# Column groups for the line matmuls and a new order of the opening work in a similarity-softmax kernel

**Trace summary.** One profiled execution on the slowest core, in us unless ns is written; L12 is line 12 of the kernel. 1 busy time (PEld: TensorE's weight loads), 2 busy tenths in 40 slices (PEclk: granted clock), 3 DMA queues, 4 the chain that ended last, 5 costly groups with the idle time before them and its releaser, 6 DMA issues.

```text
span 2733.9 us, 60001 instructions
## 1 busy us (share of the span) xinstructions
PE 2680.9 (98%) x15798; PEld 2206.8 (81%) x15798; DVE 2127.5 (78%) x5415; ACT 2115.3 (77%) x4906; POOL 1873.3 (69%) x1236
## 2 busy tenths in 40 slices
PE   6999999999999999999999999999999999999996
PEld 4888888888888888888888888888888888888885
DVE  5887787778777777777877877787777877777775
ACT  6777777777777777777777777777777777777775
POOL 4776767767676676766767667676666766667675
PEclk8999999999999999999999999999999999999998
DMA  8667676666666767676676666766667666676764
GB/s 278 196 182 190 185 192 189 189 199 190 191 190 188 197 190 193 175 195 198 187 196 181 189 184 183 192 190 191 191 177 211 190 191 191 177 208 185 193 176 127
DMA packets 246172, 520.47 MB, mean 190 GB/s; under 512 B 40872, under 2 KB 175888, under 8 KB 245753
## 3 DMA queue, kind: packets, MB, share of 16 engines
q1 hardware_dynamic: 245033, 513.33, 67.2%
q10 hardware_dynamic: 720, 2.48, 0.2%
HBM read 512.18 MB, written 3.52 MB: 189 GB/s over the span
## 4 chain that ended last, share of the span: by engine, by line
PE 97%; issue 1%; DMA 1%; DVE 0%; POOL 0%; SPq 0%; ACT 0%; POOLq 0%; DVEq 0%; ACTq 0%
PE banks L802 93%; PE banks L777 4%; DMA raw_all<-L_conv_train_feats 0%; PE banks L815 0%; DMA rkd<-rk_rows 0%; POOL tsc_all L504 0%; SPq L233 0%; DVE lo_all L642 0%; POOL prods L521 0%; POOL terms L535 0%; ACT sq_all L381 0%; DVE banks L713 0%; DVE banks L631 0%; DVE lo_all L724 0%; SPq L237 0%
## 5 line engine op out<-in xcount | busy, mean ns | idle before, releaser
L666 DVE CUSTOM_DVE_ANT_0 banks<-banks,labb 121x484 f32<-121x484 f32 x1920 | 1270.3, 668 | 552.7 <-ACT banks L400 546.6
L400 ACT ACTIVATE banks<-banks 121x484 f32<-121x484 f32 x1920 | 1077.9, 561 | 573.3 <-PE banks L802 561.6
L802 PE MATMUL banks<-hi_all,te_hi 128*121 128x484 f32 x3840 | 1472.5, 383 | 10.3 <-DVE lo_all L724 9.4
L802 PE MATMUL banks<-lo_all,te_hi 128*121 128x484 f32 x3840 | 1466.2, 382 | 0.0
L802 PE MATMUL banks<-hi_all,te_lo 128*121 128x484 f32 x3840 | 1156.3, 382 | 2.0 <-issue 1.9
L498 POOL TENSOR_TENSOR sumsq<-sq_all 128x484 f32<-128x484 f32 x484 | 597.2, 1234 | 805.9 <-DVE lo_all L642 805.5
L504 POOL TENSOR_TENSOR tsc_all<-raw_all,rkb 128x968 f32<-128x968 f32 x483 | 1103.9, 2285 | 30.9 <-DMA rkb<-rkd 29.8
L802 PEld LDWEIGHTS banks<-hi_all,te_hi 128*121 128x121 f32 x3840 | 700.3, 182 | 164.0 <-issue 22.9
L802 PEld LDWEIGHTS banks<-hi_all,te_lo 128*121 128x121 f32 x3840 | 700.0, 182 | 147.7 <-issue 4.8
L802 PEld LDWEIGHTS banks<-lo_all,te_hi 128*121 128x121 f32 x3840 | 700.0, 182 | 140.3
L642 DVE TENSOR_TENSOR lo_all<-tsc_all,hi_all 128x968 fp32r<-128x968 f32 x481 | 624.9, 1299 | 0.6 <-ACT hi_all L388 0.6
(11 more groups left out here) (68 smaller groups left out, 462.4 us busy)
## 6 DMA issues: line engine op xcount, KB each, us to landing
raw_all<-L_conv_train_feats SPq DMA_DIRECT2D x495, 484.0 KB, 7.2
rkb<-rkd SPq DMA_DIRECT2D x485, 242.0 KB, 6.9
labb<-labd SPq DMA_DIRECT2D x482, 228.8 KB
te_both<-L_conv_test_feat SPq DMA_DIRECT2D x17, 484.0 KB, 8.9
te_both<-L_conv_train_labels SPq DMA_DIRECT2D x32, 226.9 KB, 3.7
rkd<-rk_rows SPq DMA_DIRECT2D x260, 2.8 KB
te_rkb<-rkd SPq DMA_DIRECT2D x17, 242.0 KB, 5.3
one<-quotd SPq DMA_DIRECT2D x68, 58.6 KB
```

What stands on the lines that cost most here:

```text
L400: act.activation(bank, bank, ACT.Exp, accum_out=column(den, par, s, t)).then_inc(exped, 1)
L666: dve.tensor_tensor_reduce(out=s_bank[(s * JT + t) % BANKS], in0=s_bank[(s * JT + t) % BANKS], in1=labb[s % LAB][:, :], scale=1.0, scalar=0.0,
L802: mm = pe.matmul(s_bank[(s * JT + t) % BANKS], te_part(te, par, c, t), part[:, c, :], start=(k == 0), stop=(k == 5))
```

**Starting point.**

| | before |
|---|---|
| median of 3 runs | 2737.48 us (2735.98 to 2738.38) |
| the profiled execution's own time | 2736.42 us |
| its span, first to last instruction | 2733.9 us |
| TensorE matmul (PE) busy | 2680.9 us, 98% of the span |
| VectorE (DVE), ScalarE (ACT), GpSimd (POOL) busy | 2127.5, 2115.3 and 1873.3 us |
| share of PE in the chain that ended last | 97%, of it the score matmuls (L802) 93%, the norm matmuls (L777) 4% |
| mean granted TensorE clock | 0.993 |

**Computes.**

```python
tr = tr / jnp.sqrt(jnp.einsum('bij,bij->bj', tr, tr))[:, None, :]
te = te / jnp.sqrt(jnp.einsum('bij,bij->bj', te, te))[:, None, :]
sim = jnp.einsum('bij,bik->bjk', te, tr)
sim = sim.reshape(nseq, p2, nmem, p2).transpose(2, 0, 1, 3)
labels_down = _bilinear(train_labels, (wf, hf)).reshape(nmem, nseq, p2)
p = jax.nn.softmax(softmax_temp * sim, axis=3)
pmt_down = jnp.einsum('mnij,mnj->mni', p, labels_down).reshape(nmem, nseq, wf, hf)
pmt = _bilinear(pmt_down, (wl, hl))          # 22x22 -> 88x88
mean = jnp.mean(pmt, axis=0, keepdims=True)
std = jnp.std(pmt, axis=0, ddof=1, keepdims=True)
certainty = jnp.exp(ALPHA / (1.0 + std ** 2) - ALPHA)
return certainty * mean + test_scores
```

**Change tried.** The three line matmuls of a sequence are each cut into three, of 32, 32 and 24 output partitions. The six matmuls of a score block come in another order: the four that read `hi` first, the two that read `lo` last, and TensorE's waits for the low parts move to the first matmul that reads them. In the opening the first six pairs are loaded ahead of everything but the test features, the labels behind the tenth pair and in rows of 704 B where they were rows of 352 B. Pairs 10 to 15 are loaded from ScalarE's queue, two of them behind squares 4 and 5, two behind squares 10 and 11 and two behind the copy of the first root. The label additions on VectorE and the label store follow the first inverse roots. ScalarE's roundings of pairs 0 to 2 and GpSimd's scaling of pair 2 stand ahead of squares and additions of later pairs, and three PSUM regions of the opening change places.

```diff
--- before.py
+++ after.py
@@ -43,7 +43,7 @@
 
 
 FIRST = 2 * U
-NEAR = 11
+NEAR = 10
 
 FIN = 5
 STEPS = 3
@@ -176,8 +176,8 @@
         te_bank = psum[1][:, 3, 0:PIX]
 
 
-        te_first, first_pair, first_rk = psum[0][:, 0:2, 0:PIX], psum[0][:, 2:4, 0:PIX], psum[1][:, 0, 0:PIX]
-        n_next = psum[1][:, 1, 0:JP]
+        te_first, first_pair, first_rk = psum[1][:, 0:2, 0:PIX], psum[0][:, 2:4, 0:PIX], psum[0][:, 0, 0:PIX]
+        n_next = psum[0][:, 1, 0:JP]
         n_sum, n_y, n_z = (n_bank[:, k * P:k * P + JP] for k in range(3))
 
         const_in, tables_in, lab_in, te_in, x_in = sem("const_in"), sem("tables_in"), sem("lab_in"), sem("te_in"), sem("x_in")
@@ -203,7 +203,7 @@
 
         tr_v = train_feats.rearrange("m n (p c) h w -> m n p c (h w)", c=CC)
         te_v = test_feat.rearrange("o n (p c) h w -> (o n) p c (h w)", c=CC)
-        lab_v = labels.rearrange("m n (h y r) x -> n h m y r x", h=2, r=UPS)
+        lab_v = labels.rearrange("m n (h y r) x -> n h m y (r x)", h=2, r=UPS)
 
         def lab_of(region):
             return region[0:60].rearrange("p (y r x) -> p y r x", y=WF // 2, r=2)
@@ -234,7 +234,7 @@
 
             def labels_of(region, n):
                 for h in range(2):
-                    sp.dma_start(region[30 * h:30 * h + NMEM], lab_v[n, h, :, :, 1:3, :]).then_inc(lab_in, 16)
+                    sp.dma_start(region[30 * h:30 * h + NMEM].rearrange("p y r x -> p y (r x)"), lab_v[n, h, :, :, WL:3 * WL]).then_inc(lab_in, 16)
 
             def keep_labels(n, par):
                 sp.wait_ge(lab_sum, n * 2 + 2)
@@ -286,23 +286,23 @@
             for done, many in ((quot_out, ROUND_DONE), (maps_in, MAPS_DONE), (x_in, 16), (out_done, 16)):
                 sp.sem_inc(done, many)
             sp.dma_start(te_raw, te_v[0]).then_inc(te_in, 16)
-            load(0, 0, 0)
-            load(1, 1, 0)
+            for q in range(U):
+                load(q, q, 0)
             sp.dma_start(tempc[:, :], temp.rearrange("(o t) -> o t", o=1).broadcast_to((P, 1))).then_inc(const_in, 16)
+            for q in range(U, NEAR):
+                load(q, q, 0)
             labels_of(lab_first, 0)
-            for q in range(2, NEAR):
-                load(q, q, 0)
-            keep_labels(0, 0)
             keep_roots(0, 0, 7)
             sp.wait_ge(rk_out, 64)
             spread_test(0)
             spread(0, 0)
             spread(1, 0)
+            keep_labels(0, 0)
+            spread(2, 0)
+            spread(3, 0)
             sp.wait_ge(labd_out, 32)
             for q in range(LABELS):
                 spread_labels(q, 0)
-            spread(2, 0)
-            spread(3, 0)
             sp.wait_ge(laid, 1)
             spread(4, 0)
             for q in range(SQUARE, RAW):
@@ -426,24 +426,30 @@
 
             act.sem_inc(evened, 1)
             act.sem_inc(certified, 1)
+            def load(q):
+                act.dma_start(raw[q], tr_v[q, 0]).then_inc(tr_in[q], 16)
+
             square_test(0)
             for q in range(FIRST):
                 square(q, q, 1)
-                if NEAR <= q + 5 < SQUARE:
-                    act.dma_start(raw[q + 5], tr_v[q + 5, 0]).then_inc(tr_in[q + 5], 16)
+                if q >= FIRST - 2:
+                    load(q + 2)
+                elif q >= U - 2 and q < U:
+                    load(q + (NEAR - U + 2))
             heat_test(0)
             act.wait_ge(rkb_in[0], 16)
             act.copy(first_rk, rkb[0][:, :]).then_inc(laid, 1)
+            for q in range(FIRST + 2, SQUARE):
+                load(q)
             act.wait_ge(te_scaled, CC)
             act.copy(te_hi[:, 0:CC * PIX].rearrange("p (c k) -> p c k", c=CC), te_first).then_inc(te_rounded, 1)
-            square(FIRST, FIRST, 1)
             act.wait_ge(first_scaled, 1)
             act.copy(hi[0], first_pair).then_inc(rounded, 1)
-            square(FIRST + 1, FIRST + 1, 1)
             round_up(1, 1)
-            for q in range(FIRST + 2, SQUARE):
+            square(FIRST, FIRST, 1)
+            round_up(2, 2)
+            for q in range(FIRST + 1, SQUARE):
                 square(q, q, 1)
-            round_up(2, 2)
 
             def sequences(guarded):
                 with act.Fori(0, NSEQ // 2) as n2:
@@ -564,13 +570,11 @@
 
             pool.sem_inc(mulled, 1)
             scale(1, 1, 1)
+            scale(2, 2, 1)
+
+            pool.wait_ge(rest, 2)
             pool.wait_ge(added, FIRST)
-            add(FIRST, FIRST)
-            add(FIRST + 1, FIRST + 1)
-
-            pool.wait_ge(rest, 2)
-            scale(2, 2, 1)
-            for q in range(FIRST + 2, SQUARE):
+            for q in range(FIRST, SQUARE):
                 add(q, q)
             scale(3, 3, 1)
 
@@ -705,17 +709,17 @@
             dve.sem_inc(summed, SUMMED0)
             dve.wait_ge(const_in, 16)
             dve.tensor_scalar(hot[:, :], tempc[0:1, :], tempc[0:1, 0:1], LIMIT * LIMIT, ALU.mult, ALU.is_gt).then_inc(hot_ready, 1)
-            add_labels(lab_first, 0)
             for step in range(RSQ):
                 inverse_root(0, step)
+            add_labels(lab_first, 0)
+            dve.wait_ge(added, FIRST)
+            dve.tensor_copy(n_sum, n_next).then_inc(carried, 1)
             dve.wait_ge(te_heated, 1)
             for c in range(CC):
                 dve.tensor_tensor(te_first[:, c, :], te_raw[:, c, :], te_bank, ALU.mult).then_inc(te_scaled, 1)
             dve.wait_ge(laid, 1)
             dve.tensor_tensor(first_pair, raw[0], first_rk.rearrange("p (o k) -> p o k", o=1).broadcast_to((P, CC, PIX)),
                               ALU.mult).then_inc(first_scaled, 1)
-            dve.wait_ge(added, FIRST)
-            dve.tensor_copy(n_sum, n_next).then_inc(carried, 1)
             dve.wait_ge(te_rounded, 1)
             te_at = slice(0, CC * PIX)
             dve.tensor_tensor(te_lo[:, te_at].rearrange("p (c k) -> p c k", c=CC), te_first,
@@ -792,13 +796,17 @@
                 at = (par * CC + c) * PIX + t * JP
                 return part[:, at:at + JP]
 
-            def scores(q, s, par, t):
+            def scores(q, s, par, t, n):
                 if t == 0:
-                    pe.wait_ge(rest, q + 1)
+                    pe.wait_ge(rounded, q + 1)
                 pe.wait_ge(summed, q * JT + (t + 1))
                 high, low = hi[s % HI], lo[s % LO]
-                for k, (te, c, part) in enumerate([(te_hi, 0, high), (te_hi, 0, low), (te_hi, 1, high), (te_hi, 1, low),
-                                                   (te_lo, 0, high), (te_lo, 1, high)]):
+                for k, (te, c, part) in enumerate([(te_hi, 0, high), (te_hi, 1, high), (te_lo, 0, high), (te_lo, 1, high),
+                                                   (te_hi, 0, low), (te_hi, 1, low)]):
+                    if t == 0 and k == 2 and n is not None:
+                        pe.wait_ge(te_ready, n * CC + CC)
+                    if t == 0 and k == 4:
+                        pe.wait_ge(rest, q + 1)
                     mm = pe.matmul(s_bank[(s * JT + t) % BANKS], te_part(te, par, c, t), part[:, c, :],
                                    start=(k == 0), stop=(k == 5))
                 mm.then_inc(scored, 1)
@@ -812,7 +820,9 @@
                 pe.wait_ge(evened, n + 1)
                 pe.wait_ge(te_scaled, n * CC + CC)
                 for k in range(3):
-                    mm = pe.matmul(line_bank[:, k, :], up[:, k, :], gram[:, :] if k < 2 else one[:, :, NMEM], start=True, stop=True)
+                    for a in range(0, WL, 32):
+                        b = min(a + 32, WL)
+                        mm = pe.matmul(line_bank[a:b, k, :], up[:, k, a:b], gram[:, :] if k < 2 else one[:, :, NMEM], start=True, stop=True)
                 mm.then_inc(lined, 1)
 
             pe.sem_inc(lined, 1)
@@ -827,14 +837,14 @@
                     row(te_sc, n_sum, U, None).then_inc(te_added, 1)
 
             pe.wait_ge(carried, 1)
-            pe.wait_ge(rest, 1)
+            pe.wait_ge(first_scaled, 1)
             with pe.Fori(0, NSEQ // 2) as n2:
                 for s, par, i, u in slots():
                     q, n = n2 * TWO + s, n2 * 2 + par
                     if i == 0 and u == 0:
-                        pe.wait_ge(te_ready, n * CC + CC)
+                        pe.wait_ge(te_rounded, n + 1)
                     for t in range(JT):
-                        scores(q, s, par, t)
+                        scores(q, s, par, t, n if i == 0 and u == 0 else None)
                     if u == 2:
                         norm(n2 * (TWO // U) + (s // U + 2), (s // U + 2) * U, n + 1 if i == 1 else None)
                         if i == 2:
```

**After the run.** The kernel needs nearly the same time, 0.16% less.

The changed kernel takes 2732.65 us (median of 20 runs, 2729.75 to 2734.71) where the kernel before took 2736.61 us beside it (20 runs, 2735.32 to 2738.63). The ratio is 0.9984, 95% interval 0.9978 to 0.9990: faster by 0.16%, 4.0 us. The profiled execution took 2732.06 us, its span is 2729.9 us where it was 2733.9 us.

The account below looks back on a forecast made before the run. TensorE was taken to bound the kernel, with 97% of the span from first to last score matmul in the chain of waits. 5.5 us from the opening and 1 us from the lines gave 2731.0 us, range 2727.0 to 2734.5 us.

Parts of the forecast that it names:

- its two terms: Opening, where TensorE waits: 5.5 us won; line matmuls in the loop: 1 us won.
- the gain would most likely be over 0.2%: Whole kernel: under 2732.0 us, chance 0.6; within 0.2% had 0.36, slower 0.04.
- a third part that the sum had put at nothing: Score matmuls in the loop: as many as before, one more wait a pair expected met long before, no term in the sum.
- The step of the forecast that failed: Line matmuls: eighteen at the norm instructions' 29 ns take 0.52 us where six took 0.58 us; 16 times 0.06 us, 1 us.
- The forecast's own parts: Opening: roots 4.3 us earlier less 0.5 to 1.5; high part 1.7; square out 1.0 less 0.4; written as 5 to 6.5 us.
- The first inverse roots come 4.3 us earlier: Opening: with the labels behind pair 9, the first six squares and the first inverse roots come 4.3 us earlier.
- the gap of 5.5 us: Opening: third square comes 5.5 us behind the second, since two label loads stand between; squares otherwise follow every 1.2 us.
- 0.5 to 1.5 us is given back by the trip of the roots: Opening: the roots' store, 3.6 us, queues behind pairs 6 to 9 and labels, and ScalarE's loads share engines; costs 0.5 to 1.5 us.
- Starting on the high part and taking a square out from between the roundings saves 2.3 us: Opening, lower parts: high-part start saves 1.7 us, moving a square up to 1.0 us, less some 0.4 us for two loads.
- The score matmuls stay as many, with one more wait a pair, met long before.: Loop: score matmul count unchanged; the added wait per pair is expected to be met long before.
- the strongest way to the other side: Loop: mid-block low-part wait or slower column-group change costs 20 ns in each of 480 pairs, 9.6 us, ending at 2740.5 us.

**Why the prediction was right about the whole and wrong about its two terms.**

The forecast was 2731.0 us, 6.5 us faster than before's 2737.48 us: 5.5 us from the opening and 1 us from the line matmuls. The change measured 4.0 us beside the kernel before (2732.65 us against 2736.61 us, ratio 0.9984, interval 0.9978 to 0.9990). Direction and range (2727.0 to 2734.5 us) held; that the gain would most likely be over 0.2% did not, and both terms were mis-sized, in opposite directions, while the loop gave back a third part that the sum had put at nothing. That the time fell into the range is luck: some 3.7 us too little for the lines stand against 2.8 us too much for the opening and some 3.8 us of losses in the loop that the traces showed.

**The main cause is the line matmuls, and they were put at a fifth of their worth.** With them alone in the kernel before it took 2731.49 us, 4.6 us less than the 2736.09 us beside it. In the trace the step from the last score matmul of a pair across norm and line matmuls to the next score matmul fell from 2.18 to 1.88 us, 16 times: 4.7 us. A step with the norm matmuls alone takes 1.69 us in both, so six line matmuls cost 0.49 us and eighteen narrow ones 0.19 us. The step of the forecast that failed took the pace of the norm matmuls, 29 ns each, for the new ones. But those move 121 columns and these 22: eighteen in 0.19 us are 11 ns each. The starts in the trace show what such a pace is made of. The norm matmuls start in sets of four on four column groups, 6 to 7 ns apart, and a set follows the one before after some 104 ns; the narrow line matmuls start in sets of three, 6 ns apart, and a set follows after 25 to 32 ns. The wide ones had followed each other after some 80 ns, one at a time. The Trainium skill has the mechanism in "TensorE: Matmul & The Clock Gate", section "Why this matters for your kernels": outputs placed at PSUM partitions in steps of 32 land in distinct column groups, whose matmuls run at the same time. The trace agrees: starts 6 ns apart, of matmuls recorded with about 0.2 us each. That explains why three narrow ones take hardly longer than one. Why a set then takes less than half of a wide matmul's time isn't separated: that the moving columns set it is argued from the two kinds of set, and the weight loads got narrower too (32 columns in 0.11 us for 88 in 0.16 us); no run varied one alone.

**The opening was put at 5.5 us and gave 2.7.** The first score matmul came 3.4 us earlier (33.02 us for 36.37 us) and the fourth pair 2.65 us earlier. With the new opening alone, the order of matmuls and the lines as before, the fourth pair came 2.5 us earlier, and the kernel took 2734.97 us against 2736.09 us, a difference whose interval (0.9987 to 1.0005) holds zero. The forecast's own parts (4.3 us less 0.5 to 1.5 us, 1.7 us, and up to 1.0 us less 0.4 us) add up to 4.1 to 6.1 us, where it wrote 5 to 6.5 us. Term by term:

- "The first inverse roots come 4.3 us earlier": they came 3.1 us earlier. Of the missing 1.2 us, 0.8 us is the second square, which came later than before. The other 0.4 us is TensorE's sum of the last square, which took 1.08 us where it had taken 0.66 us; no clock is on record there, but where a trace has a granted clock of 0.50 at that sum it took 1.06 us. This part changes from one execution to the next: in another trace with the same work ahead of it the sum took 0.67 us, at a granted clock of 1.00. Nor were the label loads alone in the gap of 5.5 us between the second and the third square, to which the forecast put it down: the load of the temperature stood there too.
- "0.5 to 1.5 us is given back by the trip of the roots": 1.9 us was, from 7.3 to 9.25 us between the last store's issue and the scaling of the test features, and 0.1 us in the issue of the stores. As far as these runs show, the trip waits for the work that the DMA engines were given before it, from whichever queue. With the labels on ScalarE's queue the trip was as long (9.4 us); with the labels loaded early again, and all else as changed, the roots came at 21.7 us and the trip took 5.5 us, so that the test features' root arrived 0.4 us sooner than with the labels moved. Earlier roots were traded for a longer wait.
- "Starting on the high part and taking a square out from between the roundings saves 2.3 us" (1.7 and 1.0 less 0.4 us): it did at first, 6.45 us became 4.14 us.
- What the forecast had not counted: TensorE starts at the lower of its two clocks, 1.2 GHz, and the rise didn't come earlier by as much as the start. Before, it ran at half from 36.4 to 40.9 us; after, from 33.0 to 39.0 us. So 0.7 us of the 3.4 us was lost again in the first three pairs (6.0 us at half speed in place of 4.5 us). With the new order of score matmuls alone the start came 0.86 us earlier, the rise not, and the fourth pair 0.06 us earlier. Nor is the clock the only limit: with the labels on ScalarE's queue the start (32.25 us) and the rise (36.7 us) both came earlier, but TensorE then waited 1.1 us for VectorE, and the fourth pair came at 53.03 us, as with the change.

**"The score matmuls stay as many, with one more wait a pair, met long before."** TensorE's waits for the low part in mid-block are indeed not to be found. But the small gaps between score matmuls grew by 1.7 us in all, 3.5 ns a pair, in each of the five traces with the new order (25.2 to 25.3 us) against the three with the old one (23.4 to 23.8 us). The forecast had named such a loss as the strongest way to the other side, for a wait in mid-block or a slower change of column group, at 20 ns a pair (which by its own sum ends at 2740.6 us, not 2740.5 us); it came at a sixth of that size. It goes with the order and not with the added wait: the wait stands in the first of a pair's four blocks, whose steps together are 0.5 ns shorter, and the other three, without it, are longer by 1.3 to 1.6 ns each. Why the order costs this isn't shown. With the new order alone in the kernel before it took 2738.23 us against 2736.09 us, with an interval (0.9997 to 1.0015) that holds zero; in the trace it gives back more in the loop than it gains at the start.

So the 4.0 us of the two traces' spans is this sum: 2.65 us won by the fourth pair, 4.7 us won by the lines, 1.9 us lost in small gaps and norm steps, 1.9 us lost where the loop jumps back, 0.4 us won behind the last score matmul. The jumps' part looks like chance of one execution: with the same loop, three variants of the change showed 4.9, 5.6 and 6.2 us there where the profiled run of the change showed 7.8 and the kernel before 5.9. The medians of the parts, each run alone in the kernel before, add up to nearly the same: -4.6 us for the lines, -1.1 us for the opening and +2.1 us for the order make -3.6 us. Each of the three is known to some 2.5 us only, so that the sum comes out this well proves little.

**What to carry to other kernels.**

Don't price matmuls on column groups by the pace of others with more moving columns: three small matmuls on 88 output partitions, each cut into three groups, fell from 0.49 to 0.19 us together, and once in each of 16 sequences on the busiest engine that was as much as the whole gain. Before moving a load to bring a result forward, ask whether the next transfer will then wait for that very load: in these runs the work given to the DMA engines shortly before a round trip through memory counted, the queue hardly. And a start brought forward is won in full only where the rise of TensorE's clock comes forward with it, and no other engine holds up what follows: here the start came 3.4 us earlier, the rise 1.9 us.

**What the runs showed of the hardware that was not expected.**

Where a load of one value to 128 partitions stands, the DMA engines moved far less. The windows of the kernel after show it (us, busy time and instructions of each engine, granted clock, DMA share, GB/s); the second is the stretch in which the 4-byte packets of the temperature stand, and the last the one in which the roots' trip waits:

```profile
8.00:11.00 3.00, 2.63 (x44) 1.34 (x36) 0.00 (x0) 2.62 (x3) 0.00 (x0) 1.00 1.01 409
11.00:13.00 2.00, 1.65 (x32) 1.18 (x32) 0.00 (x0) 1.63 (x3) 0.00 (x0) 1.00 0.42 151
13.00:20.50 7.50, 3.55 (x60) 1.79 (x50) 3.38 (x12) 2.94 (x4) 0.00 (x0) 1.00 1.03 392
20.50:24.50 4.00, 1.12 (x20) 0.68 (x24) 0.00 (x0) 1.76 (x3) 0.00 (x0) 1.00 0.51 102
```

The DMA engines fall from 409 to 151 GB/s there, and before the change from 410 to 74 GB/s at 6.0 to 7.5 us, where the same load stood; so a part of the gap that the forecast gave to the labels was probably this load's (the first label packets ran there as well; no run moved this load alone). (No clock record reaches this stretch of the run after, so its 1.00 says nothing; sixteen of the matmuls that sum the squares take 1.03 us there, 0.62 us at the higher clock.) In the last stretch, while the roots' trip waits, the DMA engines are busy for half of the time, and from 22.5 us on most of them are idle. The DMA view of 20 to 25 us, in 40 slices:

```profile
DMA  9999999999999697553222010000000000099489
GB/s 254 200 239 149 180 130 220 228 206 192 212 160 177 124 190 161 123 114 57 82 87 76 23 48 17 23 23 23 23 23 23 23 23 23 28 217 310 186 310 341
```

A steady 23 GB/s, with the label rows' packets of 704 B one behind the other until 24.4 us, looks like a single engine still at work while the others are done. The store of the roots, whose own last packet starts at 22.3 us, lands at 23.7 us in that time; what it waited for, and whether the temperature's load put that engine behind, isn't shown.

At each jump back of the loop TensorE stands idle for a moment with nothing in the profile that it waits for. From the chain of waits after:

```profile
368.68 2.45 PE banks L810 x10
371.13 0.80 issue
371.93 8.28 PE banks L810 x37
```

Ten matmuls into the new round it stops for 0.8 us; packets on instruction queues run until just ahead of it (two of 8 KB until 371.2 us), as they do at other times too. The seven jumps of an execution cost 4.8 to 7.8 us in the eight traces, and some 0.2 to 1.5 us each. In the Trainium skill, "Runtime: NRT & Kernel Launch", section "Instruction fetch mechanics", a taken branch to code that isn't at hand forces a fetch before execution goes on; the trace agrees in that the stops stand behind the jumps, and no run here took the jumps away.

The label loads, written with rows of 704 B where they had rows of 352 B, made no difference to the DMA: both pages count 246172 packets, 40872 of them under 512 B, and the opening's labels are 660 packets of 704 B in both traces.
